# Attention with norms by one operation with two scalars, head outputs added as they are read from PSUM, and routing's transposes a step later

### Which function is being tuned?

```python
def _layernorm(x, axis=-1, eps=1e-05):
    ...
    return (x - m) / jnp.sqrt(v + eps)

def attention(x, w_qkv, w_ky, w_proj):                 # on _layernorm(x), 16 heads of 16
    q, k, v = ...                                      # x @ w_qkv.T, split into heads
    L = einsum('bhqd,bhkd->bhqk', q, k) * scale
    L_y = einsum('bhqd,bhkd->bhqk', q, k_y) * scale    # k_y from x @ w_ky.T
    agg = sum(exp(clip(L_y, -15.0, 15.0)) * mask, -1) + EPS
    r = log(abs(L) + EPS) - log(agg + EPS)
    w = softplus(r) * mask
    A = w / (sum(w, -1) + EPS)
    return (A @ v) @ w_proj.T                          # x1 = x + this

def routing(x1):                                       # on z = _layernorm(x1)
    score = softmax(z @ Wg + bg);  gate = max(score);  idx = argmax(score)
    pos = ...                                          # number of earlier tokens with the same idx
```

### What was edited?

The two norms (`normalise` of the attention's input and `token_rows` of its output) use `tensor_scalar` with two per-partition scalars in place of `scalar_tensor_tensor`, whose second input was the reciprocal deviation broadcast along the row. The buffer `av` and GpSimd's addition at step 44 go: VectorE now adds each "back" product into `t1` as it reads it from PSUM, in place of copying it to `av`, after the fourth "cum" product of that batch was read. The division waits for the fourth of these additions. In the table, routing's transposes, logits and places of a batch come one step later (65, 66 and 69), and with them GpSimd's counting and ScalarE's exponential (67). The step of the norm itself, 63, stays.

```diff
--- before.py
+++ after.py
@@ -161,7 +161,7 @@
             34: (("av", 0, "ACT"),), 36: (("av", 1, "ACT"), ("back", 0, "DVE")), 38: (("back", 1, "DVE"),),
             39: (("av", 2, "ACT"),), 41: (("av", 3, "DVE"), ("back", 2, "DVE")), 43: (("back", 3, "DVE"),),
             48: (("oT", 0, "DVE"), ("oT", 1, "DVE")), 49: (("proj", 0, "DVE"),), 50: (("proj", 1, "DVE"),),
-            64: (("zT", 0, "DVE"), ("zT", 1, "DVE")), 65: (("logits", 0, "DVE"),), 68: (("place", 0, "DVE"),)}
+            65: (("zT", 0, "DVE"), ("zT", 1, "DVE")), 66: (("logits", 0, "DVE"),), 69: (("place", 0, "DVE"),)}
     FIRST, LAST = -16, WIN * (BATCH - 1) + 72
 
 
@@ -219,7 +219,6 @@
         shift = sb("a_shift", [P, TILES, HEADS])
         headT = sb("a_headT", [P, 2, SEQ])
         v_sum = sb("a_v_sum", [P, 2, HEADS, HD + 1])
-        av = sb("a_av", [P, TILES, HEADS, HD + 1])
         t1 = sb("a_t1", [P, 2, TILES, HEADS, HD + 1])
         den = sb("a_den", [P, TILES, HEADS])
         rden = sb("a_rden", [P, TILES, HEADS])
@@ -280,7 +279,6 @@
         w_full = sem("w_full")
         abs_done = sem("abs_done")
         ln_done = sem("ln_done")
-        t2_ready = sem("t2_ready")
         norm_step = sem("norm_step")
         o_ready = sem("o_ready")
         zstep = sem("zstep")
@@ -457,16 +455,10 @@
                         pool.wait_ge(v_sum_step, START + 2 * n + 1)
                         pool.tensor_tensor(v_sum[:, 1, :, :], v_sum[:, 0, :, :], part[2], ALU.add)\
                             .then_inc(v_sum_step, 1)
-                    if at == 44:
-                        was_read(pool, "cum", n, 3)
-                        was_read(pool, "back", n, 3)
-                        a = t1[:, n % 2, :, :, :].rearrange("p t h d -> p (t h d)")
-                        pool.tensor_tensor(a, a, av[:, :, :, :].rearrange("p t h d -> p (t h d)"), ALU.add)\
-                            .then_inc(t2_ready, 1)
                     if at == 62:
                         pool.wait_ge(zveps_ready, START + n + 1)
                         pool.tensor_tensor(zrstd[:, :], zveps[:, :], c["power"][:, :], ALU.pow).then_inc(zrstd_ready, 1)
-                    if at == 66:
+                    if at == 67:
                         count_earlier(n)
                     if at == 70:
                         scatter(n)
@@ -728,7 +720,7 @@
                             was_read(act, "cum", n - 1, 3)
                         act.activation(shift[:, :, :], inv1[:, :, :], ACT.Ln, scale=EPS, bias=1.0)\
                            .then_inc(shift_ready, 1)
-                    if s - WIN * n == 66:
+                    if s - WIN * n == 67:
                         act.wait_ge(below_ready, START + n + 1)
                         act.activation(below[:, :, :], below[:, :, :], ACT.Exp).then_inc(exp_ready, 1)
 
@@ -752,9 +744,8 @@
             def normalise(n):
                 dve.wait_ge(rstd_ready, START + n + 1)
                 for t in range(TILES):
-                    last = dve.scalar_tensor_tensor(out=x_in[:, t, :], in0=x_in[:, t, :], scalar=mv[:, t, 0:1],
-                                                    in1=rstd[:, t:t + 1].broadcast_to([P, D]),
-                                                    op0=ALU.subtract, op1=ALU.mult)
+                    last = dve.tensor_scalar(x_in[:, t, :], x_in[:, t, :], mv[:, t, 0:1], rstd[:, t:t + 1],
+                                             ALU.subtract, ALU.mult)
                 last.then_inc(xn_ready, 1)
 
             done = [0]
@@ -783,9 +774,8 @@
                 dve.wait_ge(zrstd_ready, START + n + 1)
                 dve.tensor_scalar(row[:, n % 2, :, ID], c["token"][:, :], float(SEQ * n), None, ALU.add)
                 for t in range(TILES):
-                    last = dve.scalar_tensor_tensor(out=row[:, n % 2, t, 0:D], in0=row[:, n % 2, t, D:2 * D],
-                                                    scalar=zmv[:, t, 0:1], in1=zrstd[:, t:t + 1].broadcast_to([P, D]),
-                                                    op0=ALU.subtract, op1=ALU.mult)
+                    last = dve.tensor_scalar(row[:, n % 2, t, 0:D], row[:, n % 2, t, D:2 * D], zmv[:, t, 0:1],
+                                             zrstd[:, t:t + 1], ALU.subtract, ALU.mult)
                 last.then_inc(z_ready, 1)
 
             def over_experts(a):
@@ -855,12 +845,13 @@
                         last = dve.tensor_tensor(a, src, a, ALU.mult)
                     last.then_inc(dve_read, 1)
                 elif kind == "back":
-                    after(dve, t2_ready, n)
+                    if i == 0:
+                        was_read(dve, "cum", n, 3)
                     filled(dve, kind, n, i)
                     k, e = i // 2, i % 2
-                    dve.tensor_copy(av[:, :, k * HPC:(k + 1) * HPC, :].rearrange("p t (r e) d -> p t e r d", e=2)[:, :, e],
-                                    src.rearrange("p (t r m) -> p t r m", t=TILES, r=ROWG)[:, :, :, 0:HD + 1])\
-                       .then_inc(dve_read, 1)
+                    part = t1[:, n % 2, :, k * HPC:(k + 1) * HPC, :].rearrange("p t (r e) d -> p t e r d", e=2)[:, :, e]
+                    dve.tensor_tensor(part, src.rearrange("p (t r m) -> p t r m", t=TILES, r=ROWG)[:, :, :, 0:HD + 1],
+                                      part, ALU.add).then_inc(dve_read, 1)
                 elif kind == "av":
                     heads_free(dve, n, i)
                     filled(dve, kind, n, i)
@@ -910,7 +901,7 @@
                 dve.reciprocal(inv2[:, :, :], agg2[:, :, :]).then_inc(inv_ready, 1)
 
             def divide(n):
-                dve.wait_ge(t2_ready, START + n + 1)
+                was_read(dve, "back", n, 3)
                 dve.tensor_scalar(den[:, :, :], t1[:, n % 2, :, :, HD], EPS, None, ALU.add).then_inc(norm_step, 1)
                 dve.wait_ge(norm_step, START + 2 * n + 1)
                 dve.reciprocal(rden[:, :, :], den[:, :, :]).then_inc(norm_step, 1)
```

### Where does the old version spend its time?

One profiled execution on the slowest core, in us unless ns is written; L12 is line 12 of the kernel. 1 busy time (PEld: TensorE's weight loads), 2 busy tenths in 40 slices (PEclk: granted clock), 3 DMA queues, 4 the chain that ended last, 5 costly groups with the idle time before them and its releaser, 6 DMA issues. The chain is left out here.

```text
span 3238.6 us, 55004 instructions
## 1 busy us (share of the span) xinstructions
PE 2840.4 (88%) x20256; PEld 2088.7 (64%) x20256; DVE 1784.8 (55%) x3600; ACT 1553.6 (48%) x2715; POOL 1693.8 (52%) x1974
## 2 busy tenths in 40 slices
PE   5999999999999998589998369898989869689998
PEld 2455445555555455379997258687877858579997
DVE  1557667666667667434443544655647347434443
ACT  3666656656566664144543244343526235344543
POOL 5566666666666663167776702020202037667775
PEclk9999999999999998789999579999999979789999
DMA  4741111111110101054542541414233068454542
GB/s 141 216 132 34 34 34 34 34 34 34 34 34 34 34 27 51 22 188 143 182 142 94 195 141 26 159 46 139 67 116 90 16 215 274 158 189 140 183 141 91
DMA packets 216868, 331.45 MB, mean 102 GB/s; under 512 B 37207, under 2 KB 125401, under 8 KB 215120
## 3 DMA queue, kind: packets, MB, share of 16 engines
q1 hardware_dynamic: 195920, 274.18, 27.6%
q0 software_dynamic: 16384, 45.99, 3.7%
q10 hardware_dynamic: 4352, 8.39, 0.7%
HBM read 206.70 MB, written 126.44 MB: 103 GB/s over the span
## 5 line engine op out<-in xcount | busy, mean ns | idle before, releaser
L399 POOL TENSOR_SCALAR a_e<-a_e 128x512 f32<-128x512 f32 x640 | 402.1, 628 | 114.3 <-ACT a_e L714 64.1
L714 ACT ACTIVATE a_e<-a_ps 128x512 f32<-128x512 f32 x640 | 330.2, 604 | 264.6 <-PE a_ps L506 264.3
L934 DVE TENSOR_TENSOR a_weight<-a_ps,keep 128x512 int32<-128x512 int32 x640 | 396.8, 683 | 87.4 <-PE a_ps L531 87.4
L1140 PE MATMUL e_ps<-e_w_halves,e_hT 128*128 128x256 f32 x3072 | 376.2, 284 | 0.0
L1140 PEld LDWEIGHTS e_ps<-e_w_halves,e_hT 128*128 128x128 f32 x3072 | 370.6, 192 | 0.2
L1125 PE MATMUL e_ps<-e_rowsT,e_w_halves 128*128 128x512 f32 x1536 | 358.7, 393 | 4.2 <-DVE e_rowsT L1173 4.2
L708 ACT ACTIVATE a_weight<-a_weight 128x2048 f32<-128x2048 f32 x160 | 305.4, 1909 | 110.2 <-DVE a_weight L934 110.2
L1160 ACT ACTIVATE e_ps<-e_ps,e_b 128x512 f32<-128x512 f32 x256 | 169.5, 662 | 371.2 <-PE e_ps L1125 357.8
L1125 PEld LDWEIGHTS e_ps<-e_rowsT,e_w_halves 128*128 128x128 f32 x1536 | 289.4, 190 | 64.0 <-issue 5.0
L1446 POOL TENSOR_TENSOR s_tbd<-s_qv,head_of 128x2048 f32<-128x2048 f32 x8 | 32.2, 4049 | 540.5 <-ACT s_qv L1678 540.5
L1179 DVE TENSOR_TENSOR e_hT<-e_ps,e_hT 128x512 fp32r<-128x512 f32 x256 | 177.0, 692 | 213.1 <-ACT e_hT L1162 213.1
(11 more groups left out here) (245 smaller groups left out, 5475.2 us busy)
## 6 DMA issues: line engine op xcount, KB each, us to landing
e_w<-in_w SPq DMA_DIRECT2D x64, 1024.0 KB, 10.6
rows<-a_row SPq DMA_DIRECT2D x8, 4128.0 KB, 30.8
e_rows<-rows SPq DMA_DIRECT2D x32, 1032.0 KB, 5.0
s_hb<-hT SPq DMA_DIRECT2D x64, 512.0 KB, 4.0
yT<-s_yts SPq DMA_DIRECT2D x64, 256.0 KB, 2.0
o_yT<-yT SPq DMA_DIRECT2D x16, 1024.0 KB, 6.6
a_x<-in_x SPq DMA_DIRECT2D x16, 512.0 KB, 5.1
a_xres<-in_x SPq DMA_DIRECT2D x16, 512.0 KB
```

What stands on the lines that cost most here:

```text
L399: pool.tensor_scalar(unit, unit, HIGH, LOW, ALU.min, ALU.max).then_inc(clip_step, 1)
L714: act.activation(e_ring[:, G % E_RING, r, :], ps[:, unit_no["E", n, g, r] % BANKS, :], ACT.Exp, scale=0.25).then_inc(exp_done, 1)
L934: dve.tensor_tensor(w_ring[:, G % W_RING, r, :].bitcast(I32), ps[:, unit_no["W", n, g, r] % BANKS, :].bitcast(I32), keep[:, KEEP[g % 5], : ...
L1140: last = pe.matmul(ps[:, 6 + t % 2, 0:D], hT[:, a, j, t * P:(t + 1) * P], w2_halves[:, b, j, :], start=((a, b, j) == terms[0]), stop=((a, ...
```

### How fast was the old version?

| what | value |
|---|---|
| time, median of 3 | 3238.53 us |
| the profiled execution: its own time, its span | 3240.27 us, 3238.6 us |
| TensorE busy over the span | 2840.4 us, 88% |
| VectorE busy | 1784.8 us, 55% |
| ScalarE busy | 1553.6 us, 48% |
| GpSimd busy | 1693.8 us, 52% |
| attention stage, read from the instructions | about 45 to 1310 us |
| norms of the attention's output, VectorE | 64 operations, 42.8 us |
| sums of the head outputs, GpSimd | 16 operations, 42.0 us |

### What was expected?

The prediction took TensorE to set the pace in the attention stage. Its terms, 30 + 4 + 3 - 6 = 31 us off 3238.5, gave 3207 us, with 3186 to 3226 as the range.

### Faster or slower?

The edit saved 1.5% of the run time.

The kernel after takes 3189.93 us (median of four runs, 3188.34 to 3191.72) against 3238.75 us for the kernel before in the same comparison: 48.8 us less, ratio 0.9851 with a 95% interval of 0.9834 to 0.9868. The profiled execution took 3191.72 us against 3240.27 us.

What follows compares the result with a forecast made beforehand.

Steps and rivals of the forecast that it cites:

- TensorE sets the pace; GpSimd has 70 us in 200 to spare: Attention stage, steady 200 us: TensorE busy 190.94 us, so work saved on VectorE or GpSimd counts only where TensorE waits.
- The 1.9 us wait vanishes and gives 25 us: Routing's transposes: TensorE's wait for VectorE's last normalised row should vanish, about 25 us in 13 batches, 30 over 16.
- GpSimd's addition matters little in the steady state: GpSimd's 2.63 us addition per batch, among its clips: removing it matters little in steady state but shortens the tail.
- VectorE pays nothing for it: VectorE's addition read from PSUM, replacing the copy: no added cost, 435 ns against the copy's 438.
- The norm's chain becomes 1.2 us shorter: Four row norms ahead of routing's transposes: from 726 ns each to at most 438, 1.2 us or more off the chain.
- The crowded step costs 6 us: Transposes and first cumulative product share a step and two PSUM banks; waiting for a 689 ns copy costs about 6 us.
- The tail: After the last batch: about 2.6 + 1.2 us shorter, and another 3 us allowed for the lighter VectorE.
- The way to a slower time: Cumulative product waits out the whole 0.69 us copy, later waits take back the 25 us: about 3250 us; chance slower 0.03.

### Why the direction was right, the gain larger, and the reasons only half right

The forecast was 3207 us, between 3186 and 3226; the measured time is 3189.93, a gain of 48.8 us where 31 were forecast.

**The main cause.** The attention stage was held by two chains of nearly equal length, and the longer one set the time of a batch, its period. One is TensorE's work, with a wait of 1.9 us per batch ahead of routing's transposes. The other passes through 38.4 us of unbroken GpSimd work per batch, with the addition of the head outputs in its midst. The change shortens both, so the period of a batch falls from 77.7 to 75.5 us, 25 us over twelve periods; either cut alone leaves the other chain in place. With the addition put back on GpSimd, and all else changed, the kernel took 3211.48 us, and with the transposes put back a step 3201.14 us, against 3189.93 us. On top of this, eight falls of TensorE's granted clock to the lower of its levels went, 10.5 us; the later step alone or the faster norms alone were enough for that. The last three batches gave 11.4 us more, and the start 0.7.

**"TensorE sets the pace; GpSimd has 70 us in 200 to spare": wrong, the step that failed.** TensorE's 190.94 busy us of 200 and GpSimd's 130.36 are averages over parts of the period with different limits. GpSimd's spare time lies nearly all in one half of the period; in the other, from its reciprocal deviation to its scatter, it is never idle for more than 0.1 us at a time. In the kernel before and in three kernels that also keep the addition on GpSimd (with the later step, with the faster norms, with both) the period was this stretch plus 39.26 us or 0.01 more, and TensorE waited 3.8 to 13.4 us in twelve periods for GpSimd's masks. In the four kernels with the addition moved to VectorE it did not wait for them at all. Of busy matmuls the Trainium skill, "Perfetto Trace Analysis", section "Identifying the Most-Contended Engine", says that their share is no good measure of how near a kernel is to its limit, and asks for the arithmetic done and the share of the weight loads instead. The trace fits it: where matmuls showed 190.94 of 200 us the weight loads showed 101.54, and after the change 105.06, so the same engine did 3% more in the same time.

**"The 1.9 us wait vanishes and gives 25 us": half right.** The wait vanished, but with the later step alone the period went from 77.68 to 77.64 us. TensorE's idle time moved to waits for GpSimd's masks, from 8.9 to 18.0 us, and to the cumulative product, 14.6 us. That run's 16.6 us are mostly the falls of the clock, about 10.5, and a shorter end, 6.7. With the norms already faster and the addition still on GpSimd the step was worth 4.7 us (3216.18 to 3211.48) and nothing in the period. With the addition already off GpSimd, the same step was worth 11 to 33 us: 3201.14 to 3189.93 with the faster norms, 3223.22 to 3189.85 without them, the latter with six falls of the clock in it. So it was luck that the shorter periods came to 25 us, the figure forecast for the wait: without the moved addition the later step leaves the period where it was.

**"GpSimd's addition matters little in the steady state": wrong.** It was priced only in the tail, at 2.6 us. Left on GpSimd with all else changed, it cost 21.6 us (3211.48 against 3189.93). That VectorE pays nothing for it held: 437 ns for the addition from PSUM, 438 for the copy.

**"The norm's chain becomes 1.2 us shorter": a term mis-sized, and its use missed.** Four norms in the steady part went from 2.74 to 2.42 us, 0.3 us and not 1.2. The bound was a copy from PSUM of 438 ns, and the new form did take about 0.40 us with no GpSimd operation beside it, and as the first of its four in the steady part. The other three of the four, each with GpSimd operations beside it for some nine tenths of its time, took 0.70 to 0.79. What the norms alone did earn, 21.7 us (3216.18), came from elsewhere: no falls of the clock, 10.5 us, and GpSimd operations beside them that became shorter, 38.42 to 37.58 us per batch, 10 us in twelve periods. Once the step and the addition were in, the norms earned nothing: 3189.85 us without them. The Trainium skill, "GPSIMD Engine Reference", section "Specifications", states that GpSimd's interfaces to SBUF are shared with VectorE and contended by VectorE operations with two SBUF inputs or in a two-port mode. The trace agrees for the norm with two inputs: four clips took 2.93 us beside it and 2.69 beside no norm. Beside the new one they took 2.80; that it runs in a two-port mode no run shows.

**The falls of the clock: not in the sum.** The rows showed a clock of 0.99 in the steady stretch, and the forecast went past the missing hundredth. It was eight falls of some 3 us in twelve periods, each behind transposes ahead of which TensorE had stood idle for 1.92 us; such a period took 78.94 instead of 77.68 us. With idle times of 1.85 us at the same place six falls came in thirteen batches, with 1.60 or 1.53 us or none at all, none. These 10.5 us are the largest part of the 18 us by which the gain exceeded the forecast. That the idle time is what brings them is shown by taking it away; why only some batches had one was not tried.

**"The crowded step costs 6 us": right in size.** After the change the cumulative product waits 0.5 us per batch for the transposes' copy, 6.5 us in thirteen batches. With the later step alone the same wait was 14.6 us.

**The tail: right in size, its parts not.** From the thirteenth to the sixteenth transposes the change took off 11.4 us. The sum held about 12 for this part: 5 of the 30 us for the wait, 4 for the division and the norm, 3 for lighter VectorE. Over the same three batches the later step alone took off 6.7 us, the addition alone 3.4 and the norms alone 0.2. TensorE's waits for the last three norms, 19.0 us before and 13.7 after, are 5.3 of the 11.4; the rest was not isolated.

**The way to a slower time** was that the wait merely moves. With the step alone it did move, by nearly all of its 1.9 us, yet the time fell even there, since the falls of the clock went with it and the end became shorter.

### What carries over to other kernels?

An engine with a third of its time to spare can still set the pace, if its idle time lies in one part of a period and its work without a gap in the other: look for the longest stretch in which an engine never waits, and for the constant left when it is taken off the period. Where two chains are nearly equal, one cut alone shows little of its worth in the period: here the step took 0.04 us off it, the norms 0.84 and the addition 0.30, and all three together 2.14. The times alone hide this (16.6, 21.7 and 14.7 us alone, 48.8 together, and 47.7 without the norms at all), since step and norms each removed the same falls of the clock. So test each part by leaving it out of the whole as well. A mean clock of 0.99 in a steady stretch is worth a look in finer windows.

### What did the runs show of the hardware that was not expected?

- After 1.9 us of idle TensorE the granted clock fell to the lower of its two levels for some 3 us in eight of twelve periods, at 1.3 us of the period each; with 1.85 us idle at the same place it fell behind six of thirteen, and with 1.6 us or less behind none.
- A VectorE norm of 256 columns took 398 ns at its shortest and 698 in the median with two scalars, 470 and 823 with a broadcast second input. With no GpSimd operation beside them the norms took 402 to 408 and 471 to 479 ns. In the steady part the first of the four was as short, and the other three took 695 to 789 and 822 to 847. GpSimd operations beside a norm become longer too, and less so with the two-scalar form: its addition of 1088 columns took 2.46 us at its shortest, 2.65 beside the old form and 2.52 beside the new one.
